# Attention values in two stretches of eight units per pair, with eight places for probabilities and a second buffer for the adds

## The diff under test

Values are done in two stretches of eight units, after unit 9 (units 0 to 7) and after unit 1 of the next pair (units 8 to 15). In the first the shift stands after two units and the sums of the first half after six (seven in pair 0); in the second the sums of the second half stand after four. Probabilities get eight places in layer 0, two of them in memory of weight and bias slots (`prob_more`). The adds of second halves have their own buffer (`acc_second`), except in the last pair. In pairs after the second every maximum stands amid scores; pair 1 has three behind them. The third bank pair for scores is in use from unit 10 of pair 4 instead of from pair 5. Bias preparation, sums copies, inversions and DMAs are reordered to match.

```diff
@@ -62,13 +62,12 @@
 UNITS = (2 * QT, KEY_T)
 ADDS = (2 * QT - 2, KEY_T - 1)
 PARTS = (2, 1)
-GROUPED = 4
 LATE = 3
 WARM_UP, MID, REWARM = 15, 1, 3
 
 
 ORDER = (list(range(QT)), [1, 2, 3, 0, 4])
-P_SLOTS = 6
+P_SLOTS = (8, 6)
 LAST = PAIRS - 1
 EARLY = 4
 
...
@@ -127,9 +126,9 @@
 
 
 
-BEFORE = [1] * 9 + [0, 0] + [1] * 5
+BEFORE = [1] * 2 * QT
 BEFORE_FIRST = [1] * 8 + [0, 0, 0] + [1] * 5
-BEHIND = [u in (1, 5) for u in range(2 * QT)]
+BEHIND_SECOND = [2 * (u == 1) + (u == 5) for u in range(2 * QT)]
 IN_V = 8
 SHIFT_AT = 9
 
...
@@ -201,12 +200,19 @@
     return adds_before(f, p) + max(u, 1)
 
 
+THREE_FROM = units_before(0, LAST - 1) + 10
 EVERY_UNIT = [(f, p, u) for f in range(LAYERS) for p in range(PAIRS) for u in range(UNITS[f])]
 
 
+def prob_ring(ug):
+
+    first = units_before(1, 0)
+    return (ug - first) % P_SLOTS[1] if ug >= first else ug % P_SLOTS[0]
+
+
 def slot_at_unit(f, ug):
 
-    u = ug - units_before(0, LAST)
+    u = ug - THREE_FROM
     if f == 0 and u >= 0:
         return u % 3
     return (ug + f) % 2
...
@@ -379,6 +385,7 @@
     raw.append(m.put("raw4", [128, CT, CHUNK], at=m.at + 6 * KB))
     w_lo.append(m.put("w_lo4", [128, CT, CHUNK], F32R, at=m.at + 6 * KB))
     m.at += 20 * KB
+    prob_more = [m.put(f"prob_more{n}", [128, 2, 2, HALF], at=at) for n, at in enumerate((slot_at[0], bias_at[0]))]
     b_hi, b_lo, b_hi_raw, b_lo_raw = [], [], [], []
     for s, at in enumerate(bias_at):
         b_hi.append(m.put(f"b_hi{s}", [128, TOKENS], F32R, at=at))
...
@@ -392,6 +399,7 @@
     packed = [m.put("packed0", [128, 2, 2, HALF], F32R, at=slot_at[1]),
               m.put("packed1", [128, 2, 2, HALF], F32R, at=one + 28 * KB)]
     max_wide0 = m.put("max_wide0", [128, 4, 256], F32R, at=slot_at[0] + 8 * KB)
+    acc_second = m.put("acc_second", [128, 2, HALF], at=slot_at[1] + 8 * KB)
 
 
 
...
@@ -508,7 +516,11 @@
         return score[:, (n // 2 + f) % 2, n % 2, 0:CHUNK]
 
     def prob_at(ug, keys=128, queries=HALF):
-        return prob[0:keys, ug % P_SLOTS, :, 0:queries]
+
+        n = prob_ring(ug)
+        if n < P_SLOTS[1]:
+            return prob[0:keys, n, :, 0:queries]
+        return prob_more[int(ug >= units_before(0, LAST - 1) + QT)][0:keys, n - P_SLOTS[1], :, 0:queries]
 
     def in_halves(f):
 
...
@@ -541,15 +553,13 @@
             return 1
         if p == LAST:
             return 0 if h else 2
-        if p == LAST - 1 and h:
-            return 2
-        if h or p == 0:
-            return (2 * ((maxima_until(p + 1, 1) if h else maxima_until(p, 10)) - IN_V) + 2) % 3
         return 2
 
-    def acc_at(f, p):
-
-        return acc1[:, p % 2, :, :] if f else acc[:, :, :]
+    def acc_at(f, p, h=0):
+
+        if f:
+            return acc1[:, p % 2, :, :]
+        return acc_second[:, :, :] if h and p < LAST else acc[:, :, :]
 
     def spread_at(f, p, h, n, k):
 
...
@@ -744,26 +754,27 @@
             for p in range(PAIRS):
                 if p:
                     broadcast(p - 1, 0)
-                pack(p, 1)
+                pack(p, 1, range(1))
                 if p:
                     gather(p - 1, 1)
+                pack(p, 1, range(1, 3))
+                if p:
+                    store(p - 1, 1)
+                    broadcast(p - 1, 1)
                 if p + 3 < PAIRS:
                     load_bias(p + 3)
-                if p:
-                    store(p - 1, 1)
-                if p == LAST - 1:
-
-                    sp.wait_ge(shift_mm, LAST + 1)
-                    weights(0, 9)
-                if p:
-                    broadcast(p - 1, 1)
                 if p == LAST:
                     sp.wait_ge(score_ok, unit_no(0, LAST, QT - 1))
                     weights(0, 10)
-                gather(p, 0)
                 if p < LAST:
                     pack(p + 1, 0, range(1))
+                gather(p, 0)
                 if p == LAST - 1:
+
+                    sp.wait_ge(shift_mm, LAST + 1)
+                    sp.wait_ge(pv_done, unit_no(0, LAST - 1, QT - 1))
+                    sp.wait_ge(added, add_no(0, LAST - 1, QT - 1))
+                    weights(0, 9)
                     all_packed(LAST - 1)
                     weights(0, 11)
                 store(p, 0)
...
@@ -826,13 +837,15 @@
                                 continue
                             gp.wait_ge(prob_ok, ug + 1)
 
-                            if t == 1 and part_no(f, p, h) > 1:
-                                gp.wait_ge(sum_mm, part_no(f, p, h) - 1)
+                            ahead = 1 if p == LAST and h else 2
+                            if t == 1 and part_no(f, p, h) > ahead:
+                                gp.wait_ge(sum_mm, part_no(f, p, h) - ahead)
+                            into = acc_at(0, p, h)
                             if t > 1:
                                 gp.wait_ge(added, before + h * half_adds(p) + t - 1)
 
-                            with_ = prob[:, (ug - 1) % P_SLOTS, :, :] if t == 1 else acc[:, :, :]
-                            nc.gpsimd.tensor_tensor(acc[:, :, :], with_, now, ALU.add).then_inc(added, 1)
+                            with_ = prob_at(ug - 1) if t == 1 else into
+                            nc.gpsimd.tensor_tensor(into, with_, now, ALU.add).then_inc(added, 1)
                             continue
                         if u == 0:
                             continue
...
@@ -963,10 +976,12 @@
                 t, a, b = unit_at(f, u)
                 keys = keys_of(f, t)[1]
                 act.wait_ge(score_ok, ug + 1)
-                if ug >= P_SLOTS:
-                    act.wait_ge(pv_done, ug + 1 - P_SLOTS)
-                    act.wait_ge(added, add_no(*EVERY_UNIT[ug - P_SLOTS]))
-                    g, q, e = EVERY_UNIT[ug - P_SLOTS]
+                if ug >= P_SLOTS[f]:
+                    first = units_before(1, 0)
+                    ahead = first - 1 if first <= ug < first + P_SLOTS[1] else ug - P_SLOTS[f]
+                    g, q, e = EVERY_UNIT[ahead]
+                    act.wait_ge(pv_done, ahead + 1)
+                    act.wait_ge(added, add_no(g, q, e))
                     if g == 0 and q == LAST and e % QT > half_adds(LAST):
                         act.wait_ge(sum_mm, part_no(0, LAST, e // QT))
                 nc.scalar.activation(prob_at(ug, keys, b - a), score_at(slot_at_unit(f, ug))[0:keys, :, 0:b - a],
...
@@ -1025,28 +1040,39 @@
             for p in range(PAIRS):
                 ahead = p + 2 < PAIRS
                 for u in range(UNITS[0]):
+                    if u == 0 and p and ahead:
+                        bias_turn(p + 2, 0)
+                    if u == 8:
+                        if p < LAST:
+                            widen(p + 1)
+                        if p == 0:
+                            bias_turn(2, 0)
                     exponential(0, p, u)
-                    if ahead and u in ((1, 5) if p else (5, 9)):
-                        bias_turn(p + 2, int(u == (5 if p else 9)))
-                    if ahead and u == 9:
+                    if u == 1 and 0 < p < LAST:
+                        sums_copy(0, p - 1, 1)
+                    if u == 1 and p and ahead:
+                        bias_turn(p + 2, 1)
                         bias_first(0, p + 2)
                     if u == 1 and p:
                         out_copy(0, p - 1, 1)
-                    if p and u == (2 if p == LAST else 1):
-                        sums_copy(0, p - 1, 1)
+                    if u == 1 and p == LAST:
+                        weight_hi(0, QK_CHUNKS + V_CHUNKS)
                     if u == 3 and p:
                         out_hi(0, p - 1, 0)
-                    if u in (3, 13, 15) and p == LAST:
-                        weight_hi(0, QK_CHUNKS + V_CHUNKS + (3, 13, 15).index(u))
-                    if u == 8 and p < LAST:
-                        widen(p + 1)
-                    if u == 9 and 0 < p < LAST:
-                        sums_copy(0, p, 0)
+                    if u == 2 and p == LAST:
+                        sums_copy(0, p - 1, 1)
+                    if u == 9 and p == LAST:
+                        weight_hi(0, QK_CHUNKS + V_CHUNKS + 1)
+                        weight_hi(0, QK_CHUNKS + V_CHUNKS + 2)
                     if u == SHIFT_AT and p < LAST:
                         bias_hi(p + 1)
-                    if u == 10 and p in (0, LAST):
+                        if p == 0:
+                            bias_turn(2, 1)
+                            bias_first(0, 2)
                         sums_copy(0, p, 0)
-                    if u == 11:
+                    if u == 10 and p == LAST:
+                        sums_copy(0, p, 0)
+                    if u == (11 if p == LAST else 13):
                         out_copy(0, p, 0)
                     if u == 14 and 0 < p < LAST:
                         out_hi(0, p - 1, 1)
...
@@ -1369,12 +1397,12 @@
                         head_maximum(n)
                     if u == 1 and p:
                         normalise(0, p - 1, 0)
```

(44 more changed lines are left out.)

## The computation

```python
def _L0_conv_ref(hidden_states, Wq, bq, Wk, bk, Wv, bv, Wp, bp, rel_h, rel_w):
    ...
    q = heads(x @ Wq + bq)
    k = heads(x @ Wk + bk)
    v = heads(x @ Wv + bv)
    attn = jnp.einsum('bqd,bkd->bqk', q, k) / np.sqrt(HD)
    ...
    attn = (attn.reshape(b * NH, h, w, h, w) + rel_bias_h[:, :, :, :, None] + rel_bias_w[:, :, :, None, :]).reshape(b * NH, hw, hw)
    attn = jax.nn.softmax(attn, axis=-1)
    out = jnp.einsum('bqk,bkd->bqd', attn, v)
    ...
    return out @ Wp + bp
...
x = x + _L0_conv_ref(_gn(x), ...)
x = x + _L1_conv_ref(_gn(x), L1_conv_qkv_w, L1_conv_out_w)
```

## The kernel as it stood

| | |
|---|---|
| median of 3 runs | 656.63 us (656.58 to 656.74) |
| profiled execution | 657.1 us, span 655.3 us |
| cores | 653.7 to 655.3 us, granted clock 0.999 to 1.0 |
| TensorE (PE) busy | 644.2 us, 98% |
| VectorE (DVE) busy | 351.8 us, 54% |
| ScalarE (ACT) busy | 275.5 us, 42% |
| GpSimd (POOL) busy | 226.8 us, 35% |
| chain that ended last | PE 82%, POOL 9% |
| adds of probabilities (68 with `acc` as an input) | 167.3 us, 2461 ns each |
| probabilities (121) | 109.2 us, 913 ns each |
| maxima, VectorE (144) | 93.5 us, 686 ns each |

### One profiled run, no edit

The page is one execution under the profiler, slowest core; times in us unless marked ns, Lnnn a source line. Parts: engine busy times, 40 slices in busy tenths (PEclk is TensorE's granted clock), DMA queues, the critical chain, the costliest instruction groups (busy, mean ns, idle before and its releaser), DMA issues.

```text
span 655.3 us, 10307 instructions; the slowest of 8 cores (653.7 to 655.3 us)
## 1 busy us (share of the span) xinstructions
PE 644.2 (98%) x4144; PEld 462.6 (71%) x4144; DVE 351.8 (54%) x461; ACT 275.5 (42%) x323; POOL 226.8 (35%) x112
## 2 busy tenths in 40 slices
PE   9999999999999999999999999999999999999998
PEld 3677778888986555555556554558888989996676
DVE  5855433264555555766657642572676446516852
ACT  0533335233215857566575465640025212245530
POOL 0000000000005889887888878870020000006520
PEclk9999999999999999999999999999999999999999
DMA  8314544111035453452524436534602021111112
GB/s 242 101 48 177 132 151 135 48 50 49 1 65 85 69 106 66 65 98 48 99 50 64 83 73 148 102 102 146 208 0 95 12 89 50 49 55 59 36 49 96
DMA packets 51022, 55.68 MB, mean 85 GB/s; under 512 B 33824, under 2 KB 35872, under 8 KB 50976
## 3 DMA queue, kind: packets, MB, share of 16 engines
q1 hardware_dynamic: 50784, 54.91, 33.8%
q10 hardware_dynamic: 192, 0.13, 0.1%
HBM read 32.89 MB, written 7.91 MB: 62 GB/s over the span
## 4 chain that ended last, share of the span: by engine, by line
PE 82%; POOL 9%; DMA 3%; ACT 2%; DVE 2%; issue 1%; SPq 1%; POOLq 0%; ACTq 0%
PE score L1488 15%; PE score L1489 14%; PE score L1490 14%; PE lot L1700 11%; PE score L1636 10%; POOL acc L835 8%; PE lot L1561 7%; DMA raw<-weights 2%; PE lot L1720 2%; PE lot L1525 1%; PE lot L1488 1%; ACT prob L972 1%; PE lot L1490 1%; PE lot L1489 1%; PE lot L1606 1%; DMA kept<-r_mem 1%
## 5 line engine op out<-in xcount | busy, mean ns | idle before, releaser
L835 POOL TENSOR_TENSOR acc<-acc,prob 128x1024 f32<-128x1024 f32 x68 | 167.3, 2461 | 24.5 <-ACT prob L972 16.1
L972 ACT ACTIVATE prob<-score 128x1024 f32<-128x1024 f32 (+4 forms) x121 | 109.2, 913 | 78.4 <-PE score L1636 77.2
L1203 DVE TENSOR_REDUCE max_part<-lot 128x1 f32<-128x512 f32 x144 | 93.5, 686 | 44.5 <-PE lot L1561 40.4
L1636 PE MATMUL score<-q_hi,k_both 64*128 64x512 f32 (+4 forms) x484 | 104.0, 382 | 1.7 <-ACT prob L972 1.7
L1700 PE MATMUL lot<-prob,v 128*64 128x512 f32 (+4 forms) x504 | 105.1, 548 | 0.0
L835 POOL TENSOR_TENSOR acc<-prob 128x1024 f32<-128x1024 f32 x12 | 29.5, 2456 | 197.6 <-ACT prob L972 183.9
L1636 PEld LDWEIGHTS score<-q_hi,k_both 64*128 64x128 f32 (+1 forms) x484 | 61.5, 183 | 22.4 <-issue 9.1
L1561 PE MATMUL lot<-k_both,q_hi 64*128 64x512 f32 (+2 forms) x240 | 76.1, 405 | 0.7 <-issue 0.3
L1636 PE MATMUL score<-q_lo,k_both 64*128 64x512 f32 (+4 forms) x242 | 68.9, 362 | 0.0
L1700 PEld LDWEIGHTS lot<-prob,v 128*64 128x64 f32 (+1 forms) x504 | 31.6, 136 | 50.9 <-issue 38.8
L1102 DVE TENSOR_TENSOR w_lo<-raw,w_hi 128x1536 fp32r<-128x1536 f32 x22 | 41.7, 1897 | 48.1 <-ACT w_hi L861 48.1
(11 more groups left out here) (148 smaller groups left out, 1275.8 us busy)
## 6 DMA issues: line engine op xcount, KB each, us to landing
raw<-weights SPq DMA_DIRECT2D x24, 768.0 KB, 5.2
g_mem<-g SPq DMA_DIRECT2D x6, 1024.0 KB, 4.5
packed<-b_hi SPq DMA_DIRECT2D x96, 64.0 KB, 2.4
packed<-b_lo SPq DMA_DIRECT2D x96, 64.0 KB, 2.4
kept<-r_mem SPq DMA_DIRECT2D x24, 128.0 KB, 3.2
xr<-x_t SPq DMA_DIRECT2D x6, 512.0 KB, 6.8
xin<-x_t SPq DMA_DIRECT2D x5, 512.0 KB, 7.8
b_lo_raw<-g_mem SPq DMA_DIRECT2D x12, 128.0 KB, 3.7
```

The source lines that it names most:

```text
L835: nc.gpsimd.tensor_tensor(acc[:, :, :], with_, now, ALU.add).then_inc(added, 1)
L972: nc.scalar.activation(prob_at(ug, keys, b - a), score_at(slot_at_unit(f, ug))[0:keys, :, 0:b - a], ACT.Exp, scale=SCALE).then_inc(prob_ok, 1)
L1203: nc.vector.reduce_max(max_part[:, t, part, h:h + 1], lot[:, (2 * (n - IN_V) + h) % 3, :], AX.X)\
L1636: return nc.tensor.matmul(out_of(h), w, x, start=(k == 0), stop=(k == parts - 1))
```

## Expected

TensorE sets the pace of layer 0's attention, GpSimd close behind. Four pairs lose about 2.4 us, the first stretch gains 1, the last pair about breaks even or loses a little: 1 to 2 us in all, so 658.2 us (653.5 to 661.5).

## Measured

New time over old: 1.0258, so slower.

| | before | after |
|---|---|---|
| median | 656.68 us (656.58 to 656.85, 4 runs) | 673.72 us (672.66 to 674.67, 4 runs) |
| ratio to before | | 1.0258 (95%: 1.0245 to 1.0271) |
| spans of the cores in the profiled execution | 653.7 to 655.3 us | 667.2 to 672.9 us |
| granted clock, mean of a core | 0.999 to 1.0 | 0.987 to 0.992 |

A forecast was written before the change was run, and what follows sets the result against it.

The forecast's parts named there:

- TensorE's own work: In a pair of layer 0: about 39.3 us after the change, from score slots, 16 value units, shift, sums and entries.
- The new wait for the adds: Second half of a pair: TensorE reaches the sums at 14.6 us, the six adds end at 17.6, a 3 us wait.
- the sum: Per pair of layer 0: second half 21.9 us, first half 20.3, together 42.2 us against 41.6 before.
- What such a wait costs: Second half of a pair: the wait for adds counted only at its length, 3 us, within 21.9 us.
- The last pair: Last pair of layer 0, with fewer adds: about breaks even or loses a little.
- The gain up to the first shift: First stretch, ahead of the four pairs: gains 1 us.
- The way in which the kernel would have ended faster: Four pairs: today's waits larger or adds earlier, 3 us wait under 1, kernel about 650 us; faster overall 0.27.

The follow-up runs named there:

- both edits of the experiments: Changed kernel with second-half sums ahead of the last of eight value units, inverted after unit 5, and last-pair weight chunks rounded after units 13 and 15: 658.12 us.

## Review

### Why the prediction was wrong

It forecast 658.2 us (653.5 to 661.5); it came to 673.72. The direction was right and so was the main new wait, but the low clock behind waits and a late load in the last pair were left out, and TensorE's own work was put too low.

- **The new wait for the adds was right in three pairs of four.** The prediction said that the sums of a second half, moved to the middle of a stretch of eight values, would find GpSimd's six adds unfinished and wait 3 us in each of four pairs. Measured: 0.79, 3.08, 2.76 and 2.75 us. That TensorE's idle time came to 2.9 us a pair, as the sum had it, is in part luck: the first pair had 1.53 us for the adds of a first half instead. The adds can't start before the stretch of scores has begun, and last 2.4 to 2.5 us each.
- **What such a wait costs was too small: the first step that failed.** The sum counted a wait at its length and gave a pair of 42.2 us; it took 44.4. Behind each long wait the granted clock of the slowest core's TensorE was 0.57 to 0.64 for 4 us, and 16 value matmuls took 5.28 us and not 3.58. With the three long waits filled by three useless products each, at an unchanged place of the sums, the clock stayed at 1.00, a pair took 43.4 us, and the kernel 669.76 us. So the clock is 1.0 us of the 2.2 us by which a pair was missed. The Trainium skill, "TensorE: Matmul & The Clock Gate", section "HAM oscillation — how this bites in real kernels", describes such a loss in a kernel whose TensorE stands still between batches of matmuls and starts each at half rate; the trace agrees with the half rate (0.50 in 440 to 444 us).
- **TensorE's own work was put at 39.3 us a pair, the term of the sum that was mis-sized.** With both edits of the experiments in, at the full clock, TensorE was busy for 160.8 us in the four pairs, 40.2 a pair, against 40.8 in the kernel before. The change saved it 0.6 us a pair, not the 1.8 us that the sum implies (41.6 less 0.5 of waiting, less 39.3). This is 0.9 us of the 2.2, most of it in the first of the four pairs (42.0 us busy; the others 39.0 to 40.0). That pair holds 72 matmuls of the maxima's line, the others 64, 64 and 56 (64 in each before the change), which accounts for part of it; the rest was not taken apart.
- **The last pair was said to break even or lose a little: this step failed as well.** From the last shift to the last values it lost 7.3 us. The change had ScalarE round an output weight chunk after unit 9; the load of that chunk, behind bias copies and the reciprocal sums in SyncE's queue, landed at 435.8 us. ScalarE stood for 8.6 us and TensorE for 3.84, with a clock near 0.50 from the end of that wait until about 446 us. With the rounding of the second and third chunks alone put back behind units 13 and 15 the kernel took 668.16 us, and the stretch from the last shift to the last sums 59.4 us instead of 66.4. The prediction looked at TensorE and GpSimd there, and not at what each engine's list of work puts ahead of the probabilities. The Trainium skill, same page, section "Architectural detail: the array is 16× 32×32, not 1× 128×128", says that ScalarE's queue is a strict first-in, first-out one; the trace agrees, as the probabilities started at 438.60 us, right behind the two roundings.
- **The rest was about right.** The gain up to the first shift was put at 1 us and was 0.6. The way in which the kernel would have ended faster, that the waits in the pairs shrink to under 1 us, did not happen: they were 2.75 us and more in three of four.

The main cause of the 673.72 us, stated outright: the change makes TensorE wait for work that another engine can't deliver sooner, 2.8 to 3.1 us for the adds in three pairs and 3.84 us for late weights in the last, and on the slowest core each of these waits brings a lowered clock for some 4 to 6 us of the work behind it. Filling the three waits for the adds, with nothing else changed, gave 4.0 us back, which is the part of the clock in those pairs. With the sums of second halves moved to the end of their stretch (and their inversion put later), and the weights rounded later in the last pair, the kernel took 658.12 us, 15.6 of the 17.0 us less, with the stretches of eight, the eight places and the second buffer all kept. The long stretches themselves thus cost nearly nothing. What they gained, 2.6 us of TensorE's work in four pairs, was lost again to 3.3 us of added idle time: 658.12 us is still 0.3% over the kernel before. Which of the waits that remain there (ScalarE, 1.2 us twice; VectorE's maxima, 1.1 us; the adds of the first pair, 1.5 us) makes up that 0.3% was not tried.

### What to carry to other kernels

When a stretch of work on the limiting engine is made longer, follow the other engines' chains to the point where its results are needed: six adds of 2.4 us each end 17.7 us after the stretch of values ahead of the scores has (311.2 to 328.9 us), and no grouping of the values tried here made that shorter. An idle gap of some 3 us on TensorE cost its length and 1.3 to 1.7 us more; the one of 3.84 us cost about 7 in all, by the stretch that was 7.0 us shorter without it. Ask which list (ScalarE's, SyncE's) puts a wait for a DMA ahead of work that TensorE needs. Where a consumer was moved early to hide a copy, compare the wait that it may meet with the copy that it hides: here 2.8 us, plus 1.3 to 1.7 of clock, against 1.2.

### What was not expected of the hardware

- On the slowest core waits of 0.5 to 0.9 us (those of the kernel before), and the wait of 1.53 us in the first pair after the change, left the granted clock at 1.00; waits of 2.75 to 3.08 us brought 0.57 to 0.64 in the following 4 us, and one of 3.84 us brought 0.50. The lowered stretches lie almost wholly behind the wait: 1.00 in the 3 us of standing still, 0.59 in the 4 us of work that followed. Of the waits named here, only in the one of 3.84 us did the clock fall before its end, in the last 0.7 us. On all eight cores together, 20 of the 24 waits of 2.7 to 3.1 us for the adds brought a lowered clock and 4 left it full.
- The length of a wait alone doesn't decide. In the last pair of the changed kernel waits of 1.63 us on two other cores were followed by a clock of 0.50 to 0.51 for 2 us, which began 1.2 us or more after the wait had ended; with the sums of second halves moved to the end of their stretch, one core waited for 2.59 us at the same place and kept 1.00. What decides between them is not shown.
- Adding 2.85 us of useless products to each of three pairs made the kernel 4.0 us faster.
